# Pairwise bilinear interaction: a tile becomes every sixteenth row, x is loaded four tiles at a time, and tiles 1 to 3 are stored in fewer pieces from one to the next

**Trace summary.** One profiled execution on the slowest core, in us unless ns is written; L12 is line 12 of the kernel. 1 busy time (PEld: TensorE's weight loads), 2 busy tenths in 40 slices (PEclk: granted clock), 3 DMA queues, 4 the chain that ended last, 5 costly groups with the idle time before them and its releaser, 6 DMA issues.

```text
span 236.8 us, 3604 instructions
## 1 busy us (share of the span) xinstructions
PE 199.7 (84%) x1162; PEld 148.2 (63%) x1162; DVE 178.8 (75%) x358; ACT 163.8 (69%) x268; POOL 138.7 (59%) x171
## 2 busy tenths in 40 slices
PE   7999979999999999999997979889797979792000
PEld 2676757777768686868684757668585847572000
DVE  3988777989898888888886978788796969785000
ACT  7886896969696969696968594949596785930000
POOL 3068579595959595958585656667675656242000
PEclk9999999999999999999999999999999999999555
DMA  6999999999999999999999999999999999999950
GB/s 226 389 410 401 398 402 387 405 377 411 419 423 425 442 412 442 416 438 409 443 419 442 407 439 417 428 427 426 439 405 440 409 448 417 441 405 445 416 228 22
DMA packets 14562, 94.68 MB, mean 400 GB/s; under 512 B 1616, under 2 KB 2640, under 8 KB 10960
## 3 DMA queue, kind: packets, MB, share of 16 engines
q1 hardware_dynamic: 14256, 93.94, 95.8%
q10 hardware_dynamic: 288, 0.52, 0.7%
HBM read 9.26 MB, written 85.20 MB: 399 GB/s over the span
## 4 chain that ended last, share of the span: by engine, by line
PE 38%; DMA 33%; ACT 8%; DVE 7%; issue 5%; DVEq 0%
DMA out_dram<-out_sb 33%; PE slot L554 15%; PE slot L546 14%; DVE out_sb L457 7%; ACT x_stack L363 4%; PE slot L514 4%; ACT t_sb L371 3%; PE slot L584 3%; PE turned L539 3%; ACT W_stack L350 0%; DVEq L127 0%; DVE t_sb L417 0%; DVEq L456 0%
## 5 line engine op out<-in xcount | busy, mean ns | idle before, releaser
L457 DVE TENSOR_TENSOR out_sb<-slot,x_sb 128x544 f32<-128x544 f32 (+8 forms) x336 | 166.5, 564 | 33.3 <-PE slot L554 21.5
L554 PE MATMUL slot<-W_stack,x_stack 128*128 128x512 f32 (+15 forms) x560 | 137.7, 360 | 0.0
L363 ACT ACTIVATE x_stack<-turned 64x512 fp32r<-64x512 f32 (+1 forms) x220 | 119.6, 544 | 11.7 <-PE turned L539 8.6
L546 PE MATMUL slot<-bias_rows,ones 128*128 128x512 bf16 x336 | 110.8, 383 | 13.2 <-DVE out_sb L457 11.4
L302 POOL TENSOR_TENSOR out_sb<-t_sb,x_sb 128x576 f32<-128x576 f32 (+3 forms) x64 | 81.0, 1286 | 60.1 <-ACT t_sb L371 60.1
L554 PEld LDWEIGHTS slot<-W_stack,x_stack 128*128 128x128 f32 x560 | 95.0, 192 | 13.5 <-issue 0.3
L539 PE MATMUL turned<-ident_r,x_parts 128*128 128x128 f32 (+1 forms) x208 | 72.8, 394 | 0.5 <-ACT x_stack L363 0.5
L546 PEld LDWEIGHTS slot<-bias_rows,ones 128*128 128x128 bf16 x336 | 30.2, 97 | 44.9 <-DVE out_sb L457 17.8
L371 ACT ACTIVATE t_sb<-slot 128x1024 f32<-128x1024 f32 x32 | 32.8, 1026 | 30.9 <-PE slot L554 30.5
L539 PEld LDWEIGHTS turned<-ident_r,x_parts 128*128 128x128 f32 (+1 forms) x208 | 39.8, 195 | 1.2 <-ACT x_stack L363 0.8
L281 POOL TENSOR_TENSOR x_parts<-x_sb,x_parts 128x256 fp32r<-128x256 f32 (+2 forms) x45 | 34.0, 757 | 3.4
(11 more groups left out here) (25 smaller groups left out, 14.8 us busy)
## 6 DMA issues: line engine op xcount, KB each, us to landing
out_dram<-out_sb SPq DMA_DIRECT2D x12, 2816.0 KB, 19.6
out_dram<-out_sb SPq DMA_DIRECT2D x13, 1504.0 KB, 18.9
out_dram<-out_sb SPq DMA_DIRECT2D x13, 880.0 KB, 20.0
x_sb<-in_r_x_dram SPq DMA_DIRECT2D x16, 416.0 KB, 9.7
out_dram<-out_sb SPq DMA_DIRECT2D x3, 1280.0 KB, 8.4
out_dram<-out_sb SPq DMA_DIRECT2D x3, 720.0 KB, 7.6
out_dram<-out_sb SPq DMA_DIRECT2D x3, 576.0 KB, 8.1
out_dram<-out_sb SPq DMA_DIRECT2D x2, 784.0 KB, 8.1
```

The source lines that it names most:

```text
L363: done = nc.scalar.activation(*stack_views(t, h, k), ACT.Copy)
L457: last = nc.vector.tensor_tensor(out_sb[t % 2][:, a:a + w], slot[use_of(t, u) % SLOTS][:, at:at + w], x_sb[t % RING][:, i + 1:F, :].rearra ...
L546: nc.tensor.matmul(slot[use_of(t, u) % SLOTS][:, lo:hi], ones[:, n, :], bias_rows[:, 0:hi - lo], start=True, stop=False)
L554: done = nc.tensor.matmul(slot[use_of(t, u) % SLOTS][:, a:z], x_stack[:, place[i] * P:(place[i] + 1) * P], W_stack[:, unit_at[u] + a:unit_ ...
```

**Old kernel.**

| | before |
|---|---|
| median of 3 runs | 238.65 us |
| profiled execution, its own time | 238.58 us |
| its span in the trace | 236.8 us |
| TensorE (PE) busy | 199.7 us (84%) |
| VectorE (DVE) busy | 178.8 us (75%) |
| ScalarE (ACT) busy | 163.8 us (69%) |
| GpSimd (POOL) busy | 138.7 us (59%) |
| DMA | 14,562 packets, 94.68 MB, mean 400 GB/s |

**Reference program.**

```python
# x: (2048, 26, 32), W: (325, 32, 32), b: (325, 32), all float32
I, J = np.triu_indices(26, k=1)            # 325 pairs i < j
t = einsum('bpd,ped->bpe', x[:, I, :], W) + b[None]
return t * x[:, J, :]                      # (2048, 325, 32) float32
```

**Patch.** Tile t now holds the rows t, t + 16, t + 32, ... in place of 128 rows that follow each other, so one partition's rows of several tiles lie side by side in memory. The loads of x become seven: tiles 0, 1, 14 and 15 alone, as before, and tiles 2 to 5, 6 to 9 and 10 to 13 in one load each, with 13,312 bytes in one piece per partition in place of 3,328. All stores go to rows that lie 16 rows apart (665,600 bytes) in place of adjacent ones; the length of a piece within its row stays. Tile 1 is stored in nine pieces as before, tile 2 in five in place of nine, and tile 3 in three in place of five.

```diff
+    LOADS = [(0, 1), (1, 1), (2, 4), (6, 4), (10, 4)] + [(t, 1) for t in range(RING, TILES)]
+    load_of = {t + k: n for n, (t, tiles) in enumerate(LOADS) for k in range(tiles)}
...
     def stores_of(t):
-        return FIRST if t == 0 else SECOND if t in (1, 2) else THIRD if t == 3 else STORES
+        return (FIRST, SECOND, THIRD, STORES)[t] if t < 4 else STORES
...
-        x_sb = [sb(f"x_sb{n}", [P, F, D], fp32) for n in range(RING)]
+        x_sb = sb("x_sb", [P, RING, F, D], fp32)
...
-        x_in = [sem(f"x_in{n}") for n in range(RING)]
+        x_in = [sem(f"x_in{k}") for k in range(len(LOADS))]
...
-        def load_x(eng, t):
-            eng.dma_start(x_sb[t % RING][:, :, :], x[t * P:(t + 1) * P, :, :]).then_inc(x_in[t % RING], 16)
+        def load_x(eng, k):
+            t, n = LOADS[k]
+            eng.dma_start(x_sb[:, t % RING:t % RING + n, :, :].rearrange("p t f d -> p (t f d)"),
+                          bass.AP(x.tensor, t * F * D, [[TILES * F * D, P], [1, n * F * D]])).then_inc(x_in[k], 16)
...
-            for t in range(2, RING):
-                load_x(sp, t)
+            for k in range(2, load_of[RING]):
+                load_x(sp, k)
...
-                    sp.dma_start(bass.AP(out.tensor, t * P * COLS + a, [[COLS, P], [1, z - a]]),
+                    sp.dma_start(bass.AP(out.tensor, t * COLS + a, [[TILES * COLS, P], [1, z - a]]),
                                  out_sb[t % 2][:, a:z]).then_inc(stored[t % 2][chunk_of[lo]], 16)
                 if t + RING < TILES:
-                    load_x(sp, t + RING)
+                    load_x(sp, load_of[t + RING])
...
-                    pool.wait_ge(x_in[t % RING], 16 * (t // RING + 1))
+                    pool.wait_ge(x_in[load_of[t]], 16)
```

More of the change, by code:

```diff
@@ L215, in split_views @@
             lo, hi = PIECES[p]
-            return x_sb[t % RING][:, lo:hi, :], x_parts[t % 2][:, lo:hi, 0, :], x_parts[t % 2][:, lo:hi, 1, :]
+            return x_sb[:, t % RING, lo:hi, :], x_parts[t % 2][:, lo:hi, 0, :], x_parts[t % 2][:, lo:hi, 1, :]
         @block.sync
@@ L303, in multiply @@
                         out_sb[t % 2][:, a:a + w], t_sb[n % 2][:, at:at + w],
-                        x_sb[t % RING][:, i + 1:F, :].rearrange("p f d -> p (f d)"), ALU.mult)
+                        x_sb[:, t % RING, i + 1:F, :].rearrange("p f d -> p (f d)"), ALU.mult)
                     at += w
@@ L470, in _ @@
             _, high, _ = split_views(0, 0)
-            nc.vector.tensor_copy(high, x_sb[0][:, PIECES[0][0]:PIECES[0][1], :]).then_inc(first_high, 1)
+            nc.vector.tensor_copy(high, x_sb[:, 0, PIECES[0][0]:PIECES[0][1], :]).then_inc(first_high, 1)
             x_low(0)
```

**After the run.** About level: a run takes 0.3% less time than it did.

The kernel now takes 237.88 us (median of 13 runs, 237.72 to 238.36) against 238.63 us before (13 runs, 238.43 to 239.02). The ratio is 0.997 with a 95% interval of 0.9962 to 0.9978, so 0.75 us are gone.

The account below looks back on a forecast made before the run. The prediction took the DMA to bound the kernel, with unchanged bytes. Its terms, 0.9 + 0.2 - 0.4 = 0.7 us less, gave 237.9 us, in a range of 236.0 to 240.0 us.

Parts of the forecast that it names:

- The DMA bounds the kernel: Whole kernel: DMA share about 1.0 in nearly every stretch, 427 GB/s from 120 to 180 us while TensorE has idle time.
- Tile 2, stored in five pieces in place of nine, gains 0.9 us: Tile 2's stores: 5.33 MB take 13.6 us at the mean of 390 GB/s, 12.7 us at 420, saving 0.9 us.
- Tile 3, in three pieces in place of five, gains 0.2 us: Tile 3's stores: moving at 427 GB/s in place of 420 saves 0.2 us.
- The DMA idles 0.4 us before tile 3's first store, which now waits for unit 5 in place of unit 2, 3.9 us later: Before tile 3's first store: at 1.3 us a unit it comes 3.9 us later, mostly covered, leaving 0.4 us idle DMA.
- The larger loads of x bring nothing at the end, as the DMA pauses before tile 1's first store anyway: Start of kernel: loads finishing a microsecond earlier only lengthen the pause before tile 1's first store, which waits for arithmetic.
- Rows 665,600 bytes apart could slow the stores by 1%: Stores from tile 1's first on: 1% of 190 us, giving 239.9 us; chance 0.30 for slower by over 0.2%.

**Why the prediction was right, and where its steps were not.**

Main cause: tiles 2 and 3 are stored in six fewer, longer pieces, which cost the DMA less time for the same bytes, and the DMA has work nearly all the time. The kernel ends when the one engine of the 16 that is furthest behind is done; followed back packet by packet from the end, that engine has no gap above 0.02 us from 50 us on, before and after. With the store lists changed alone the kernel took 238.16 us in place of 238.62; with the rows and loads changed but the old lists, 238.58; with everything 237.88. The lists are thus worth 0.46 us by themselves and 0.70 us on top of the rest, two numbers that their scatter of 0.2 to 0.3 us each doesn't tell apart. So they account for 0.46 to 0.70 of the 0.75 us; how the rest divides is not shown. The time forecast was 237.9 us, and 237.88 were measured, but the terms of the sum were not right one by one, and that the time came out so closely is luck.

- **The DMA bounds the kernel.** Right. It moved 427 GB/s from 120 to 180 us before and 425 after, at a share of 1.01, and a change in its work came out at the end: 1 us less work and 0.75 us less time here, 2.6 us more work and 2.47 us more time with four further tiles in nine pieces in place of three.
- **Tile 2, stored in five pieces in place of nine, gains 0.9 us.** Mis-sized. It was read from the rates of two stretches of 5 us (369 and 412 GB/s), which hold more than that tile's stores: the 369 belong in the main to the tail of tile 1's short pieces and show up again after the change, as 350. Packet by packet (median time of each length, 8 rows an engine), a tile's stores take 12.84 us in nine pieces, 12.58 in five and 12.43 in three. So the step from nine to five is worth 0.26 us, and 0.3 us at the 0.08 us a piece that tiles 4 to 7 cost when they were cut in nine. From last landing to last landing, tile 2 took 14.15 us before and 13.50 after, with one load of x in both, but the trace before has an instruction packet in that tile (see below); with rows and loads changed and the old lists, where the packet lies in tile 3, tile 2 took 14.02 us.
- **Tile 3, in three pieces in place of five, gains 0.2 us.** About right: by the packets 0.15 us, by the price of a piece 0.16 us; from landing to landing 13.20 us became 12.80, in one trace each.
- **The DMA idles 0.4 us before tile 3's first store, which now waits for unit 5 in place of unit 2, 3.9 us later.** Wrong. This step took the nine stores of tile 1, 10.38 us, for the pace of the units. They are the pace of SyncE's queue: 1.2 us for a store's issue (39.45 us, 1.21) while many short ones are under way, and 0.33 us after the change (54.59 us). So in tile 2 the queue had lagged behind the units, and with fewer pieces it caught up: tile 2's last store is issued at 55.67 us in place of 59.63. Tile 3's first store is issued only 0.65 us later than before (61.92 in place of 61.27), not 3.9 us. It had waited before too, since its fields also come from unit 1, which GpSimd ended at 60.81 us; VectorE ended unit 5 at 61.98 us. After the change that store landed after 12.1 us, of which its own 2.88 MB take 6.8 us at 425 GB/s; some 5 us of earlier stores still lay ahead of it, so the DMA did not idle there. Some engines did idle earlier, from 51 to 52.5 us (share 0.80 after, 0.98 before); but the share there is 0.81 also with the rows apart and nothing else changed, so that is not the lists' doing, and the engine that finishes last had no gap there. The step also named a 720 KB piece as tile 2's last, which is the 576 KB piece (8.1 us to landing).
- **The larger loads of x bring nothing at the end, as the DMA pauses before tile 1's first store anyway.** Wrong on the loads, though the sum held for rows and loads together (238.58 against 238.62 us). That sum has two parts that the step left out: the rows apart, with one load a tile, took 239.04 us, 0.42 us more, and the larger loads gave 0.46 us back. Loads that end 0.71 us earlier do leave tile 1's first store only 0.06 us earlier (42.78 against 42.84 us). But the pause is not that of every engine: tile 14's load, queued ahead of that store, landed some 2 us after the store was issued (39.7 and 37.54 us). Where in the kernel the 0.46 us comes in, these traces don't show.
- **Rows 665,600 bytes apart could slow the stores by 1%.** They didn't: four tiles late in the kernel (9 to 12) took 52.02 us after the change and 52.09 before. The Trainium skill (DMA: Bandwidth & Descriptors, "Latency and other measured facts") states that DMA copies at row pitches of 2 MiB and more, in powers of two, lose a good part of their rate (164 and 103 GB/s in place of 214), and hardly any at 512 KiB (207). At this pitch of 650 KiB, no power of two, the late rate of 425 GB/s shows no such loss. What the rows did cost, 0.42 us at the end, goes with the loads of x, whose packets took 0.43 us more with one load a tile; the step named only the stores.

So the errors offset each other: the two tiles' terms, 1.1 us together, were too large by 0.4 to 0.6 us (the lists gave 0.46 and 0.70 us; six pieces at 0.08 us are 0.5 us), and the loss of 0.4 us that was set against them didn't come.

One thing can mislead whoever reads these traces tile by tile. The landing of tile 4's last store is 1.37 us earlier than before, that of tile 5's only 0.79. In every trace one instruction packet of 8,192 bytes runs on the engine that finishes last, after 79 to 84 of SyncE's recorded instructions, and it moved with the number of loads and stores: it lies at 64.92 us before, in tile 2, and at 95.63 us after, in tile 5, which took 13.7 us among tiles of 13.0. With the store lists alone it lies in tile 4 (80.24 us; 13.6 us), with rows and loads alone in tile 3 (71.63 us; 13.8 us). It falls once in the kernel before and once in the kernel after, so the end shows the change alone. Why a packet of some 0.3 us costs the tile 0.6 us stays open.

**What to carry to other kernels.**

When the DMA has a backlog to the end, count its work and not its waits: each extra store piece of a tile cost about 0.08 us here (0.46 us for six pieces in tiles 2 and 3, 1.95 us for 24 in tiles 4 to 7), and 0.10 us with the instruction packet that came with those 24, so a tile is cut only as finely as is needed to keep the DMA fed. Take the price of a transfer from its packets or from tile to tile, not from the rate of a stretch that holds several kinds of transfer. And before the spacing of issues is read as the pace of an engine, look whether the issuing queue itself is busy in between. A gain read tile by tile holds only when the packets that wander from tile to tile have fallen in both kernels.

**What the runs showed of the hardware.**

One of the 16 DMA engines finishes last by far. In both kernels the share in the last microseconds is that of a single engine (1/16 = 0.06), and the kernel's end waits for it; the view is by stretches, first the kernel before, then after.

```profile
228.00:230.00 2.00, 0.00 (x0) 0.00 (x0) 0.00 (x0) 0.00 (x0) 0.00 (x0) 0.50 0.23 96
230.00:232.00 2.00, 0.00 (x0) 0.00 (x0) 0.00 (x0) 0.00 (x0) 0.00 (x0) 0.50 0.07 30
```

```profile
228.00:230.00 2.00, 0.00 (x0) 0.00 (x0) 0.00 (x0) 0.00 (x0) 0.00 (x0) 0.50 0.21 87
230.00:232.00 2.00, 0.00 (x0) 0.00 (x0) 0.00 (x0) 0.00 (x0) 0.00 (x0) 0.50 0.06 24
```

This engine's packets are longer: before, from 110 to 220 us, a row of 22,528 bytes took it 884 ns and the others 836 (medians). Of tile 14's last store fifteen engines had told the landing by 217.97 us and the last one at 223.87 us. That also says why a tile takes 13.0 us from landing to landing late in the kernel, where 5.32 MB at 427 GB/s would be 12.5 us: a store has landed when its slowest engine is done. Why that engine is slower, no run here shows.

A second one is small. With rows 16 apart all rows of an even tile begin on a multiple of 256 bytes, and those of an odd tile 128 bytes off (41,600 is 162.5 times 256). With the rows apart and one load a tile, tiles 4, 6, 8, 10 and 12 took 12.91 to 13.00 us from landing to landing, by the trace's own landing times, and tiles 5, 7, 9, 11 and 13 took 13.05 to 13.13. Before, where each tile mixes both kinds of rows, the same tiles took 12.96 to 13.06 without that order. The Trainium skill (DMA: Bandwidth & Descriptors, "How a descriptor splits into AXI transactions") says that when a descriptor doesn't start on a multiple of 256 bytes, its first transaction starts at the boundary below, and the bytes before the start still cost time on the bus; the trace agrees in direction, by about 0.14 us a tile. Whether this is the cause, no run here shows.
